# First feed-forward: the low halves of the expert shares as second accumulating products, and the copy of the shares on ScalarE

### What does this kernel compute?

```python
scores, pk = jax.lax.top_k(all_sc, KPH)
idx = jnp.take_along_axis(all_ix, pk, axis=-1)
de = down_embed[idx]
ue = up_embed[idx]
w = jnp.einsum('btd,bthkd->bthk', hidden_states, de)
w = jax.nn.silu(w) * jax.nn.softmax(scores, axis=-1)
experts_states = jnp.einsum('bthk,bthkd->btd', w, ue)
mlp = jax.nn.silu(hidden_states @ Wg + bg) * (hidden_states @ Wu + bu) @ Wd + bd
return mlp + experts_states
```

### Which lines change?

`slot_s` holds the high and the low halves one after the other and no longer side by side. A chunk's product of 128 columns (64 slots times two halves) becomes two products of 64 columns with the same weights, `spread`: the first starts the sum in PSUM and the second adds to it. The result, 4 x 64 columns in place of 4 x 128, holds the finished shares, and ScalarE copies them out, in the first block two a unit right behind the unit's Silu and the rest at its end, in later blocks all at the unit's end. The reduction on VectorE is gone.

```diff
@@ -1123,7 +1123,7 @@
         hid_s = [sb(f"hid_s{i}", [P, 2, BLOCK], F32R) for i in range(4)]
         shares = sb("shares", [P, SLOTS, P])
         spread = [sb(f"spread{i}", [P, STEP, P], F32R) for i in range(2)]
-        slot_s = [sb(f"slot_s{i}", [P, STEP, SLOTS, 2], F32R) for i in range(2)]
+        slot_s = [sb(f"slot_s{i}", [P, STEP, 2, SLOTS], F32R) for i in range(2)]
         sel = sb("sel", [P, 4, TILES, PICKS])
         selT = sb("selT", [P, 4, P])
         numbers = sb("numbers", [P, P])
@@ -1343,8 +1343,9 @@
                     pe.wait_ge(z["spread_made"], it * CHUNKS + c + 1)
                     pe.wait_ge(z["slots_low"], it * CHUNKS + c + 1)
                     for k in range(STEP):
-                        last = pe.matmul(bank[:, k * P:(k + 1) * P], spread[c % 2][:, k, :],
-                                         slot_s[c % 2][:, k, :, :].rearrange("p s x -> p (s x)"), start=True, stop=True)
+                        for x in range(2):
+                            last = pe.matmul(bank[:, k * SLOTS:(k + 1) * SLOTS], spread[c % 2][:, k, :],
+                                             slot_s[c % 2][:, k, x, :], start=x == 0, stop=x == 1)
                     last.then_inc(z["shared"], 1)
 
                 def second(it, k, first_block, tiles):
@@ -1485,12 +1486,20 @@
                     keep_scores(0, t, t)
                 act.wait_ge(z["w_loaded"], 4 * 16)
 
+                def keep_shares(it, c, n):
+                    act.wait_ge(z["shared"], it * CHUNKS + c + 1)
+                    act.copy(shares[:, :, c * STEP:(c + 1) * STEP].rearrange("p s n -> p n s"),
+                             work[n % 4][:, 0:STEP * SLOTS].rearrange("p (n s) -> p n s", n=STEP)).then_inc(z["shares_done"], 1)
+
                 def one_block(it, side, plan, own):
                     at = fills_of(plan, own)
                     for u in range(UNITS0):
+                        now = chunks_at(u, own)
                         act.wait_ge(z["first"], it * UNITS0 + u + 1)
                         bias = bg[:, u:u + 1] if gated(u) else 0.0
                         act.activation(silu[u % 2][:, :], work[at["first", u] % 4][:, :], ACT.Silu, bias=bias).then_inc(z["silu_done"], 1)
+                        for c in (now[:2] if own else []):
+                            keep_shares(it, c, at["share", c])
                         for c in turn_at(plan, u):
                             high_row(it + 1, 1 - side, c, at["turn", c])
                         for t in score_at(plan, u):
@@ -1504,6 +1513,8 @@
                             high_w1(u + 2)
                         if own and u + 1 < UNITS0:
                             high_w2(u + 1)
+                        for c in (now[2:] if own else now):
+                            keep_shares(it, c, at["share", c])
                         for t, part in (own_parts(u) if own else []):
                             if part == 2:
                                 soften(0, t)
@@ -1650,7 +1661,7 @@
                         dve.wait_ge(z["shared"], it * CHUNKS + c - 1)
                     cols = slice(c * STEP, (c + 1) * STEP)
                     full = [P, STEP, SLOTS]
-                    one, low = slot_s[c % 2][:, :, :, 0], slot_s[c % 2][:, :, :, 1]
+                    one, low = slot_s[c % 2][:, :, 0, :], slot_s[c % 2][:, :, 1, :]
                     dve.tensor_tensor(one, selT[:, 1, cols].unsqueeze(2).broadcast_to(full),
                                       numbers[:, 0:SLOTS].unsqueeze(1).broadcast_to(full), ALU.is_equal).then_inc(z["slots_made"], 1)
                     wide = [P, STEP, P]
@@ -1663,12 +1674,6 @@
                     dve.tensor_tensor(one, one.bitcast(F32), selT[:, 2, cols].unsqueeze(2).broadcast_to(full),
                                       ALU.mult).then_inc(z["slots_low"], 1)
 
-                def keep_shares(it, c, n):
-                    dve.wait_ge(z["shared"], it * CHUNKS + c + 1)
-                    dve.tensor_reduce(shares[:, :, c * STEP:(c + 1) * STEP].rearrange("p s n -> p n s"),
-                                      work[n % 4][:, :].rearrange("p (n s x) -> p n s x", n=STEP, x=2),
-                                      AX.X, ALU.add).then_inc(z["shares_done"], 1)
-
                 def add_up(it):
                     dve.wait_ge(z["w2_used"], (it + 1) * UNITS0)
                     for t in range(TILES):
@@ -1693,7 +1698,6 @@
 
                         def keep_and_make(k):
                             if own and k < len(now):
-                                keep_shares(it, now[k], at["share", now[k]])
                                 if k + 2 < len(now):
                                     chunk(it, now[k + 2])
 
@@ -1710,8 +1714,6 @@
                             low_row(it + 1, 1 - side, c, at["turn", c])
                         for k in range(2, len(now)):
                             keep_and_make(k)
-                        for c in ([] if own else now):
-                            keep_shares(it, c, at["share", c])
                         for t, part in (own_parts(u) if own else []):
                             choose(mine, 0, t, part)
                         if plan and u == plan[0]:
```

### What does the profiler show before the change?

The page is one execution under the profiler, slowest core; times in us unless marked ns, Lnnn a source line. Parts: engine busy times, 40 slices in busy tenths (PEclk is TensorE's granted clock), DMA queues, the critical chain, the costliest instruction groups (busy, mean ns, idle before and its releaser), DMA issues. The chain is left out here.

```text
span 4643.5 us, 58976 instructions
## 1 busy us (share of the span) xinstructions
PE 4298.9 (93%) x21808; PEld 3500.3 (75%) x21808; DVE 2239.8 (48%) x5589; ACT 1549.8 (33%) x3201; POOL 340.6 (7%) x140
## 2 busy tenths in 40 slices
PE   6799997789999999999999997899999965999999
PEld 3577776668888888888888886777777844888887
DVE  2544433767666666666666652434444312222222
ACT  2455553323121212121222212554445422323232
POOL 1988000000000000000000000000000000000000
PEclk8799998889999999999999998899999987999999
DMA  5444104537465655556464654001100059101000
GB/s 194 172 164 181 55 28 146 210 124 267 154 204 168 195 182 182 190 160 213 150 199 150 207 173 141 28 15 44 36 28 28 19 197 360 77 27 54 27 27 36
DMA packets 165894, 605.09 MB, mean 130 GB/s; under 512 B 25764, under 2 KB 27812, under 8 KB 133132
## 3 DMA queue, kind: packets, MB, share of 16 engines
q1 hardware_dynamic: 159596, 543.00, 34.8%
q0 software_dynamic: 3744, 50.33, 2.7%
q10 hardware_dynamic: 2304, 8.39, 0.4%
HBM read 490.24 MB, written 111.43 MB: 130 GB/s over the span
## 5 line engine op out<-in xcount | busy, mean ns | idle before, releaser
L322 PE MATMUL ff_work<-ff_xnT_s,ff_w_s 128*128 128x512 f32 x4608 | 1102.1, 393 | 1.5 <-issue 0.8
L322 PEld LDWEIGHTS ff_work<-ff_xnT_s,ff_w_s 128*128 128x128 f32 x4608 | 873.5, 190 | 184.7 <-issue 1.7
L322 PE MATMUL ff_acc<-ff_w_s,ff_hid_s 128*128 128x512 f32 x3072 | 762.9, 397 | 0.0
L322 PEld LDWEIGHTS ff_acc<-ff_w_s,ff_hid_s 128*128 128x128 f32 x3072 | 574.3, 190 | 117.6
L1554 DVE TENSOR_TENSOR ff_hid_s<-ff_hid,ff_hid_s 128x512 fp32r<-128x512 f32 x256 | 176.8, 691 | 618.5 <-ACT ff_hid_s L1466 617.4
L322 PE MATMUL ff_work<-ff_room,ff_wexp 128*128 128x512 f32 x1536 | 368.4, 391 | 1.6 <-DVE ff_room L1912 1.6
L322 PE MATMUL ff_acc<-ff_wcon,ff_room 128*128 128x512 f32 x1536 | 368.6, 390 | 0.0
L846 PE MATMUL at_mixed<-at_v,at_ptS 128*128 128x66 f32 (+5 forms) x2560 | 329.3, 278 | 32.0 <-ACT at_ptS L924 32.0
L846 PEld LDWEIGHTS at_mixed<-at_v,at_ptS 128*128 128x128 f32 (+1 forms) x2560 | 321.9, 200 | 37.5 <-ACT at_ptS L924 37.5
L1493 ACT ACTIVATE ff_silu<-ff_work,ff_bg 128x512 f32<-128x512 f32 x128 | 88.3, 690 | 773.5 <-PE ff_work L322 773.3
L322 PEld LDWEIGHTS ff_work<-ff_room,ff_wexp 128*128 128x128 f32 x1536 | 289.7, 189 | 62.3 <-issue 2.0
(11 more groups left out here) (192 smaller groups left out, 5249.9 us busy)
## 6 DMA issues: line engine op xcount, KB each, us to landing
ff_w_s<-scratch_w1s SPq DMA_DIRECT2D x112, 1024.0 KB, 4.9
ff_w_s<-scratch_w2s SPq DMA_DIRECT2D x224, 512.0 KB, 3.7
ff_w_s<-scratch_w1s SPq DMA_DIRECT2D x112, 512.0 KB, 4.1
at_bw<-in_up_w POOLq DMA_DIRECT2D x11, 2048.0 KB, 8.1
at_bw<-in_down_w POOLq DMA_DIRECT2D x11, 2048.0 KB, 7.4
ff_xin<-scratch_x SPq DMA_DIRECT2D x17, 1024.0 KB, 6.4
scratch_w1s<-ff_w_s SPq DMA_DIRECT2D x16, 1024.0 KB, 4.9
scratch_w2s<-ff_w_s SPq DMA_DIRECT2D x32, 512.0 KB, 5.7
```

Source lines behind the costliest of these rows:

```text
L322: last = pe.matmul(out, lhsT(x), rhs(y), start=start and k == 0, stop=stop and k == 2)
```

### How long did it take before?

| | |
|---|---|
| time, median of 3 | 4646.11 us (4639.77 to 4655.16) |
| profiled execution, its own time | 4645.28 us |
| its span | 4643.5 us |
| TensorE products (PE), busy | 4298.9 us, 93%, 21808 |
| TensorE weight loads (PEld), busy | 3500.3 us, 75%, 21808 |
| VectorE (DVE), busy | 2239.8 us, 48%, 5589 |
| ScalarE (ACT), busy | 1549.8 us, 33%, 3201 |
| mean granted TensorE clock | 0.957 of full speed |

### Did it help?

New time over old: 1.018, so slower.

| | before | after |
|---|---|---|
| time, median of 4 | 4650.64 us | 4739.52 us |
| lowest to highest | 4639.77 to 4675.07 us | 4724.85 to 4747.56 us |
| ratio of the times, 95% interval | | 1.018 (1.0132 to 1.0228) |
| profiled execution, its own time (span) | 4645.28 us (4643.5) | 4747.56 us (4745.8) |
| PE busy, instructions | 4298.9 us, 21808 | 4414.2 us, 22832 |

The account below looks back on a forecast made before the run. The prediction took TensorE to bound the kernel from the stage's second block on. Added product cost of 97 us less 25 us recovered gave +72 us, hence 4718 us, range 4692 to 4746.

Parts of the forecast that it names:

- TensorE sets the pace in the later blocks: From the stage's second block on, TensorE is busy 1011.00 of 1020.00 us, so added work lengthens the run nearly one for one.
- Half the columns save little: Chunk products: 128 columns take about 0.12 us each, the attention's 66 or fewer about 0.10; the load of 128 rows sets the pace.
- A chunk's products cost 0.38 us more: Chunk products on TensorE: 0.86 us a chunk against 0.48, which is 97 us over 256 chunks.
- 0.121 us for the old ones: Price taken for each of a chunk's four 128-column products, 0.48 us a chunk.
- 0.108 us for the new ones: Price taken for each of a chunk's eight 64-column products, 0.86 us a chunk.
- Some 25 us come back through VectorE: Dropping VectorE's reduction recovers TensorE's waits: 17 us of the first block and 8 us of the later waits.
- The sum, 72 us: Whole kernel: 97 us of added product cost less 25 us recovered, so +72 us; slower given 0.92.
- The strongest way to the other side: Chunk products: 64 columns cost half, 0.06 us; only the 25 us recovered remain, 4621 us; faster by over 0.3% given 0.04.
- ScalarE has the room for the copies: In the stage, ScalarE takes a copy of half the elements; from the second block it is busy 233.00 of 1020.00 us.

### Why was the prediction right on the outcome and its cause, and short on both terms?

The main cause: the change doubles the weight loads of the chunk products, and these products are bound by their loads and not by the columns that go through. (The stage runs eight blocks of 512 tokens, the first of which also splits the weights on VectorE; a chunk is the products for four token positions, 32 to a block, made from `slot_s` and the weights `spread`, which VectorE builds. Blocks are measured between two marks, which leave 220 chunks in the later seven.) With the copy on ScalarE kept and the products set back to four a chunk, the seven later blocks took 1702.4 us instead of 1796.1; with eight products and weights of half the columns they took 1708.2 us. The kernel as changed took 4739.52 us against 4650.64, a ratio of 1.018 (1.0132 to 1.0228).

- **TensorE sets the pace in the later blocks, and what is added there lengthens the run nearly one for one.** Right. It was busy for 1702.02 of 1716.90 us before and for 1793.19 of 1796.10 after: 91.2 us more work, all of it in the chunk products (115.21 to 207.50 us), 12.0 us less idle time, 79.2 us more in all.

- **Half the columns save little, as the weight load sets the pace.** Right, and shown from three sides: from 64 to 128 columns made 1.3 us with four products and 1.7 us with eight; loads followed one another every 0.111 us with either; with weights of 64 columns, which narrow the product's result too, they did so every 0.0615 us. The prediction named the load's 128 rows; it is the columns, as that run kept the rows, and in the first attention of the kernel before (100 to 600 us) loads of 104 rows took 206 ns against 205 with 128. The Trainium skill, in "TensorE: Matmul & The Clock Gate", section "LDWEIGHTS (loading the stationary operand)", puts a load's time at about its columns divided by 1.2 GHz, by which an estimate is 107 ns for 128 columns and 53 for 64; the spacings here, 111 and 61.5 ns, agree with it, with some 4 to 8 ns on top. The same page, section "Back-to-back issue gap", states about 81 ns a product for a stream of loads and products of 128 columns; in this kernel's trace it was 111 ns, and the measurement decides here.

- **A chunk's products cost 0.38 us more, 97 us over all chunks.** Too small. The run with four products a chunk against the changed kernel gives 93.7 us in the later blocks, 0.426 us for each of their 220 chunks, and 18.1 us in the first block's stretch, 111.8 us together. The first block's part is rough: in three runs with eight products a chunk that stretch took 352.9, 356.4 and 359.8 us, at granted clocks of 0.84, 0.82 and 0.79 while the chunks were made. The term that was off is the price of one product: 0.121 us for the old ones is the 0.97 us of eight loads divided by eight, with the last load's 0.192 us in it. The 0.108 us for the new ones leaned on ten products of the attention, whose starts lie about 0.10 us apart in that short burst. But their weight loads, all of 128 columns, tell the pace:

```profile
304.52 1.20 PEld L846 LDWEIGHTS at_mixed<-at_v,at_ptS 128*128 128x128 f32 x10
```

With the last one's 0.19 us taken off, these are 0.112 us apart. Old and new chunk products are both 0.111 us apart, and that, four times for each of 220 chunks, is 98 us in the later blocks, close to the 93.7 measured.

- **Some 25 us come back through VectorE, 17 in the first block and 8 later.** VectorE's reduction did cost waits, but the size was 32.1 us, and only part of it is the waits that the prediction counted. With ScalarE's copy in place of VectorE's reduction and four products as before, the first block became 17.6 us shorter, as put, but partly by luck. In its chunk stretch the wait for `slot_s` fell from 42.3 to 34.8 us and TensorE's idle time by 7.5; another 8.9 us came off its busy time for the same number of products (487 and 488), at a granted clock of 0.87 in place of 0.81. The later blocks became 14.5 us shorter, nearly twice the 8. TensorE's idle time there fell by 10 us (14.9 to 4.8), nearly all of the 11.9 us that it had waited for `slot_s` and of which the prediction took 8 (the list after has 1.8 left). Its busy time fell by 4.5 us, and most of that is the clock again. In the kernel before, two of the sixteen waits were each followed by a stretch almost wholly at the lower of the clock's two levels, 1.2 GHz in place of 2.4. Here is the first of them, with a group of twelve like products ten us earlier to hold it against, and the window (us, then busy us of the engines; the clock is 0.53):

```profile
1134.87 2.99 PE L322 MATMUL ff_acc<-ff_w_s,ff_hid_s 128*128 128x512 f32 x12
...
1145.18 0.63 PE L1346 MATMUL ff_work<-ff_slot_s,ff_spread 128*128 128x128 f32 x4 [1.10 <-DVE ff_slot_s L1663]
1145.65 4.56 PE L322 MATMUL ff_acc<-ff_w_s,ff_hid_s 128*128 128x512 f32 x12
```

```profile
1146.00:1149.40 3.40, 3.40 (x10) 2.68 (x9) 3.37 (x8) 0.00 (x0) 0.00 (x0) 0.53 0.39 166
```

Twelve products took 4.56 us in place of 2.99, after 4 us (1142 to 1146) in which TensorE was busy for 2.75. The same came at 2392 us (granted clock 0.51 for 3.3 us, and again 4.56 us), so the two cost some 3 us, an estimate from these rows. With the copy on ScalarE the later blocks had a granted clock of 1.00 throughout.

- **The sum, 72 us.** The stage became 79.7 us longer. The cost was short by 15 us and what comes back by 7, in opposite directions, so that the sum missed by only 8: closer than the terms were, and that is luck. The whole time, 4739.52 us, lies 21.5 us above the forecast of 4718. What is left beside the stage's 8 us: 4.5 us are the median of the kernel before, which rose from 4646.11 to 4650.64 us with a fourth execution, and the other 9 or so are not settled; executions of one kernel differ by more (4639.77 to 4675.07 us).

- **The strongest way to the other side: a 64-column product costs half, and the kernel gets faster.** It fell: four products of 64 columns in place of four of 128 saved 1.3 us of the later blocks, where half the price would have saved about 49 (880 products, 0.056 us each).

- **What the prediction didn't look at.** ScalarE has the room for the copies, as was said, but they aren't cheap: 0.62 us for 256 elements. In the later blocks, where ScalarE had been busy for 372.88 of 1716.90 us, no chunk product is listed as waiting for a copy; in the first block weight loads waited 4.4 us for them. And a wait can cost more than its own length, through the granted clock, as the rows above show.

Two other rivals are ruled out by runs too: the copy on ScalarE made the kernel faster when it was tried alone (ratio 0.994, 0.9911 to 0.9969), and an order in which no product adds to what the last one wrote changed the later blocks by 0.4 us. What makes some executions reach the stage some 20 us later was not settled; runs with eight products a chunk lie on both sides of it, which shows only that it isn't the change.

### What carries over to other kernels?

Before narrowing the moving side of a product, see whether its weight load is longer. Here halving 128 moving columns saved 1.3 us of 1702.4 us in the later blocks, while halving the 128 weight columns of the changed kernel saved 87.9 (1796.1 to 1708.2). The price was the number of loads times their columns, so two short products that share their weights cost two loads; splitting a product to spare another engine an addition didn't pay where TensorE had only 14.9 us idle in 1716.9. And a change of two parts is worth pricing part by part: here the copy on ScalarE alone, with the low halves left out, took 28 us off the kernel, and the second products took 112 us.

### What did the runs show of the hardware beyond that?

ScalarE's copy of the shares, 256 elements a partition, takes longer than its copy of 512. The groups of the changed kernel in the later blocks (busy us, mean ns of one, idle us before):

```profile
L1491 ACT COPY ff_shares<-ff_work 128x256 f32<-128x256 f32 x220 | 136.0, 618 | 169.7 <-PE ff_work L1347 165.6
...
L1449 ACT COPY ff_xn<-ff_work 128x512 f32<-128x512 f32 x24 | 14.0, 585 | 115.7 <-PE ff_work L322 115.7
```

The first writes elements that lie 512 bytes apart in `shares`, the second writes them side by side. That the stride is what costs was not tried.
